# Adjacency-biased attention on one core: the scores of one unit and the reciprocals of a burst change places

**Trace summary.** How to read it: one execution, slowest core, us unless ns; L and a number is a source line. 1 busy time by engine, 2 the same in 40 slices (tenths; PEclk the granted TensorE clock), 3 DMA queues, 4 the chain that set the end, 5 groups by cost and what they waited for, 6 DMA issues and landing times.

```text
span 3162.6 us, 77046 instructions
## 1 busy us (share of the span) xinstructions
PE 2812.3 (89%) x22848; PEld 2163.0 (68%) x22848; DVE 2503.6 (79%) x4512; ACT 2046.1 (65%) x3665; POOL 2473.2 (78%) x3190
## 2 busy tenths in 40 slices
PE   4799898989989899898998989989899898999887
PEld 3676676766767677676776757767677676777655
DVE  3588887888778888788887888878888788888895
ACT  2466665667656766567665776656766567666673
POOL 0688787878878888788887888878888788888894
PEclk7899999999999999999999999999999999999999
DMA  7486466664666556565566656666465655666433
GB/s 243 140 218 174 135 180 193 173 177 140 171 185 180 171 152 179 170 191 161 143 196 175 174 161 175 179 170 181 139 191 177 182 170 141 184 189 169 128 99 125
DMA packets 290747, 536.22 MB, mean 170 GB/s; under 512 B 21984, under 2 KB 130528, under 8 KB 288224
## 3 DMA queue, kind: packets, MB, share of 16 engines
q1 hardware_dynamic: 290272, 530.67, 58.9%
HBM read 406.85 MB, written 123.73 MB: 168 GB/s over the span
## 4 chain that ended last, share of the span: by engine, by line
PE 63%; issue 12%; DVE 10%; DMA 6%; ACT 4%; POOL 2%; SPq 1%; DVEq 1%; ACTq 0%; POOLq 0%
PE ps L543 19%; PE ps L558 14%; PE ps L533 10%; PE ps L584 9%; PE ps L605 5%; PE ps L593 5%; DVE probT L773 4%; DMA x_ln<-in_x 4%; DVE neg_a L763 2%; ACT prob L657 2%; POOL tree L479 1%; DMA adj_sb<-in_adj 1%; DVE neg_sum L780 1%; ACT probT L666 1%; DVE o_hl L848 1%
## 5 line engine op out<-in xcount | busy, mean ns | idle before, releaser
L479 POOL TENSOR_TENSOR tree<-neg_a 128x512 f32<-128x512 f32 x1024 | 1336.9, 1306 | 609.0 <-DVE neg_max L763 560.5
L763 DVE CUSTOM_DVE_ANT_0 neg_a<-ps,adj_sb 128x1024 f32<-128x1024 f32 x1024 | 1246.1, 1218 | 278.6 <-PE ps L533 221.0
L657 ACT ACTIVATE prob<-neg_a,neg_max 128x1024 f32<-128x1024 f32 x1024 | 1179.5, 1152 | 386.5 <-DVE neg_max L763 308.2
L543 PE MATMUL ps<-ident,prob 128*128 128x128 f32 x8192 | 1166.7, 279 | 210.0 <-DVE probT L773 113.4
L543 PEld LDWEIGHTS ps<-ident,prob 128*128 128x128 f32 x8192 | 943.4, 142 | 491.8 <-DVE probT L773 199.3
L773 DVE COPY probT<-ps 128x512 f32<-128x512 f32 x1024 | 699.9, 683 | 198.7 <-PE ps L558 193.9
L666 ACT COPY probT<-ps 128x512 f32<-128x512 f32 x1024 | 597.4, 583 | 376.8 <-PE ps L543 308.0
L484 POOL TENSOR_TENSOR tree<-tree 128x256 f32<-128x256 f32 x1024 | 757.6, 740 | 0.1
L533 PE MATMUL ps<-k_stack,q_stack 128*128 128x512 f32 x2048 | 685.2, 416 | 63.6 <-issue 46.0
L492 POOL TENSOR_TENSOR leaf<-tree 128x128 f32<-128x128 f32 x1024 | 475.9, 465 | 0.1
L558 PE MATMUL ps<-probT,v_sb 128*32 128x256 f32 x8192 | 472.8, 383 | 0.0
(11 more groups left out here) (50 smaller groups left out, 1511.3 us busy)
## 6 DMA issues: line engine op xcount, KB each, us to landing
adj_sb<-in_adj SPq DMA_DIRECT2D x256, 512.0 KB, 3.8
q_stack<-q_split SPq DMA_DIRECT2D x256, 256.0 KB, 6.5
k_stack<-k_split SPq DMA_DIRECT2D x128, 512.0 KB, 10.4
x_ln<-in_x SPq DMA_DIRECT2D x128, 256.0 KB, 4.1
w_proj<-w_split SPq DMA_DIRECT2D x64, 512.0 KB, 5.1
k_split<-kf SPq DMA_DIRECT2D x64, 512.0 KB, 3.5
q_split<-qf SPq DMA_DIRECT2D x64, 512.0 KB, 3.5
o_split<-o_hl SPq DMA_DIRECT2D x128, 256.0 KB, 5.4
```

Source lines behind the costliest of these rows:

```text
L479: pool.tensor_tensor(tree[:, u % 2, :], neg_a[:, u % 2, 0:512], neg_a[:, u % 2, 512:1024], ALU.add).then_inc(s_tree1, 1)
L543: mm = pe.transpose(ps[:, 4 + half, c * P:(c + 1) * P], prob[:, u % 2, (4 * half + c) * P:(4 * half + c + 1) * P], ident[:])
L657: act.activation(prob[:, u % 2, :], neg_a[:, u % 2, :], ACT.Exp, bias=neg_max[:, n % 2, u % PAIR:u % PAIR + 1], scale=-1.0, accum_out=row_ ...
L763: dve.tensor_tensor_reduce(neg_a[:, u % 2, :], ps[:, 2 * (u % 2):2 * (u % 2) + 2, :].rearrange("p h m -> p (h m)"), adj_sb[:, tile % 2, :] ...
```

**Old kernel.**

- time, median of 3 (us): 3162.64 (3158.86 to 3162.88)
- profiled execution: its own time, and its span (us): 3164.39, 3162.6
- busy share: TensorE, VectorE, GpSimd, ScalarE: 89%, 79%, 78%, 65%
- idle TensorE time before the transposes (L543), all 1024 units (us): 210.0
- VectorE waiting for a burst (L773 for L558), in total (us): 193.9
- GpSimd waiting for a maximum (L479 for L763), in total (us): 560.5
- TensorE wait for VectorE's copy in the transposes of u+2, one layernorm burst, at 1471.56 us: 0.93
- mean granted TensorE clock: 0.973 of full speed

**Task.**

```python
def _L0_gnn_ref(x, spatial_encoding, edge_encoding, Wq, Wk, Wv, Wo):
    ...
    bias = (spatial_encoding + edge_encoding)[:, None]
    a = jnp.einsum('bhnd,bhmd->bhnm', q, k) * scale + bias
    row_nonzero = jnp.any(a != 0, axis=-1, keepdims=True)
    a = jnp.where(row_nonzero, a, -jnp.inf)
    p = jax.nn.softmax(a, axis=-1)
    p = jnp.where(jnp.isnan(p), 0.0, p)
    o = jnp.einsum('bhnm,bhmd->bhnd', p, v)
    o = o.transpose(0, 2, 1, 3).reshape(B, N, D)
    return o @ Wo.T
h = jnp.maximum(_layernorm(x, axis=-1), 0.0)
x = x + _L0_gnn_ref(h, adj, adj, L0_gnn_Wq, L0_gnn_Wk, L0_gnn_Wv, L0_gnn_Wo)
```

**Modification.** TensorE issues the scores of u+4 at the head of slot u+1, ahead of the transposes of u+1, where they stood at the head of slot u+2; VectorE's bias and maximum of u+4 go with them, ahead of its copy of u+1. VectorE's four operations on reciprocals go from slot u+1, where they stood ahead of the copy of u+1, to slot u, ahead of the copy of u. ScalarE's and GpSimd's lists are as they were.

```diff
@@ scores_in(u, pieces)
     if beside_product(u):
         ahead = [u + LEAD], [u + LEAD + 1]
+    elif beside_product(u - 1):
+        ahead = [u + LEAD + 1], []
     else:
-        ahead = [] if beside_product(u - 1) else [u + LEAD], []
+        ahead = [] if beside_product(u - 2) else [u + LEAD], []
     return [units_of(pieces, units) for units in ahead]
@@ VectorE, slots_of
                         bias_and_max(b, w)
                     for n in product_at(0, u, pieces):
                         sum_leaves(b, n, 1)
-                    for n in product_at(1, u, pieces):
                         reciprocals(b, n)
                     for n in product_at(-3, u, pieces):
                         sum_leaves(b, n, 0)
```

**Effect.** Slower: a run takes 0.90% more time than it did.

The change made the kernel slower: 3190.60 us, the median of 5 runs (3186.48 to 3199.47), against 3162.88 us for the kernel before in the same job (5 runs, 3158.86 to 3168.71). The ratio is 1.0090, with a 95% interval of 1.0069 to 1.0111, so about 28 us more. The profiled execution took 3189.86 us, its span 3188.1 us, at a granted TensorE clock of 0.972 of full speed (0.973 before). The clock is a small part of the difference: in both traces there are stretches in which the granted clock is 0.50 of full speed (1.2 GHz for 2.4), and summed over the trace the clock not granted is worth 83.9 us before and 89.0 us after.

What follows compares the result with a forecast made beforehand. TensorE was taken to bound the kernel just after a burst. Waits of 0 to 6 us in ordinary bursts and -4 to +8 us in those without side work summed to about 3 us more: 3166 us, range 3147 to 3182.

Steps and rivals of the forecast that it cites:

- The reciprocals fit where they go: In slot u, ahead of the copy of u: VectorE idles 1.67 us there, the four operations took about 1.6 us.
- The price of the early maximum: Copy of u+1 ends at 1519.71, wanted at about 1519.73: 0 to 0.05 us wait per burst, 0 to 6 us overall.
- Where slot u+1 has little side work: Three bursts of sixteen: copy of u+1 waits some 0.5 us, partly given back; 24 bursts, -4 to +8 us.
- The early maximum buys nothing: TensorE's 0.86 us wait before the transposes of u+4 stays, hanging on ScalarE's evacuation of the side piece at 1521.51.
- The strongest way to the other side: Bursts bound by ScalarE and VectorE gain 0.1 us per burst on average, giving 3150 us; faster by over 0.2% had 0.29.

**Why the prediction was wrong.**

**The measured outcome and its main cause.** The change made the kernel 0.9% slower, about 28 us (3190.6 against 3162.9). VectorE's copies of transposed probabilities, which TensorE's next transposes need, came late behind the work put ahead of them. About half of the loss is the new place of the reciprocals, ahead of VectorE's copy of u, whose end TensorE needs for the transposes of u+1. It shows at one burst in sixteen, at unit 64: TensorE's wait for that copy went from 0.34 to 2.03 us, and the interval to the next burst grew by 1.69 us in the median, 13.5 us over the 8 batches. The change with that burst left as before took 3175.4 us against 3160.6. Moving the reciprocals alone, in every burst, took 3191.4 us, and at unit 64 alone 3183.2.

The other half, about 15 us, isn't at unit 64. By the traces it belongs in the main to the early maximum, which stands ahead of the copy of u+1; no run isolates it, as with early scores and the reciprocals just behind the copy of u both stood ahead of that copy, and the kernel took 3242.7 us.

**"The reciprocals fit where they go": this step failed.** It set the four operations' time in the old place, 1.6 us, against VectorE's wait of 1.67 us for the burst, both read from one burst, and so put the reciprocals at no cost. Two things were wrong with that.

- The operations aren't as long in the new place. From the first of them to the start of the copy of u it is 2.5 us at unit 88 (2.04 to 4.56 us after the burst's start), against 1.5 us in the old place (1516.80 to 1518.28 us). The difference is the last multiply: GpSimd is at work when it starts in the new place, and was idle when it started in the old one (for 3.10 us, up to 1520.98 us). The last multiply went from 468 to 1360 ns in the mean. In 127 of 128 bursts it started while a GpSimd operation ran and ended 0.27 to 0.30 us after it; before, 14 of 128 did. The 0.76 us by which the copy of u is late would alone cost 0.1 to 0.3 us per ordinary burst, as the kernel with only the reciprocals moved showed; in the change the 0.46 us of early scores hide it.
- The wait of 1.67 us isn't there in every burst. At unit 64 GpSimd also does the Newton steps of the next layernorm (iterations for its reciprocal square roots), the maximum of u+3 waits 1.89 us for it, and the reciprocals start 1.2 us after the burst is over. There all of their 2.16 us, 4.83 to 6.99 us after the burst's start, stands ahead of the copy. At unit 72 of the kernel before, where GpSimd was idle from 1469.95 to 1472.72 us, the same four took 0.81 us from the first (1470.01) to the start of the next copy (1470.82), so by this estimate 0.8 us of it is the place and some 1.35 us GpSimd. With the Newton steps moved four units earlier, the extra 1.69 us at unit 64 was gone (0.06 left); and in the last batch, which has no Newton steps, the interval grew by 0.07 us with the multiply at 1.47 us.

**The price of the early maximum: right in kind, too small in size.** The prediction had the maximum of u+4 ahead of the copy of u+1 cost 0 to 0.05 us in an ordinary burst. In the trace the transposes of u+2 took 1.13 us for 1.04, and the ordinary intervals grew by 0.06 to 0.10 us in the median at nine of the sixteen places, some 6 us over 8 batches by these medians. Where slot u+1 has little side work it said some 0.5 us, in part given back. At unit 80 it was 0.54 (the copy of u+1 began 6.90 us after the burst's start, not 6.33), 4.4 us over 8 batches; at unit 72 it was given back (-0.08). A term was missing: this maximum is the first to read a new tile of the adjacency, and where that tile's DMA is late, its wait now holds the copy of u+1. In the first batch at unit 24 TensorE's wait went from 1.72 to 4.61 us by it, and with the granted clock at 0.50 behind it the interval grew by 4.56 us.

**"The early maximum buys nothing": it held.** TensorE's wait before the transposes of u+4 in the period of unit 88 stayed (0.87 us, 0.86 before), behind the same evacuation. The strongest way to the other side, a gain of 0.1 us per burst, showed at unit 0 alone (-0.12).

**The sum.** The forecast of 3166 us had 0 to 6 us for the ordinary bursts, -4 to +8 us for those with no side work (middles of 3 and 2 us, said as about 3 together), and nothing for the reciprocals. The 13.5 us at unit 64 were the largest missing term. The early maximum was put at some 3 us, where about 15 us are left with unit 64 as before. Of these the traces place 6 in the ordinary bursts, 4.4 at unit 80 and 4.6 in one burst at unit 24; why the intervals at units 16 and 24 grow by 0.2 and 0.5 us in the median in the other batches stays open.

**What to carry to other kernels.**

A gap of an engine measured in one period isn't the gap of every period: before work is put into it, look for the periods in which the engine arrives late, since the work then stands ahead of what another engine waits for. The same goes for an operation moved ahead of a copy: whatever it waits for in any period, a DMA too, the copy then waits for as well. A duration read in one place holds in another only if the engines that disturb it do the same there; ask what GpSimd does in the new place before moving small VectorE operations. And where a change has two parts, check whether one hides the cost of the other: here the early scores hide the late copy of u in ordinary bursts, and the reciprocals alone are no better than both parts together.

**What the runs showed of the hardware.**

Two of VectorE's four small float32 operations between SBUF tensors, those with two tensor inputs (the 128x256 multiply and the 128x8 operation ahead of it), never ended inside the GpSimd operation during which they started, in 127 bursts of 128. The reciprocal, with one input, took 0.18 to 0.20 us whatever GpSimd did. The 128x256 multiply took 0.42 us with GpSimd idle and 1.46 us when it started just behind the start of GpSimd's 1.28 us operation; the 128x8 comparison of the maxima took 0.12 us at its shortest and 0.78 us at unit 64 next to GpSimd. That comparison, with one tensor input, ended inside GpSimd's operation in 22 bursts of 127 and about 0.03 us behind its end in most others. The copy of the transposed probabilities from PSUM was not touched: 674 to 693 ns after the change, 682 in the mean, 683 before. The Trainium skill, page "SBUF — State Buffer", section "SBUF: two separate sides", calls VectorE's and GpSimd's shared ports "an **exclusive lock**, not a bandwidth split", held for a whole instruction, for VectorE operations in a two-port mode or, against a GpSimd operation that reads SBUF, with two SBUF inputs. The trace agrees: the multiply ended 0.27 to 0.30 us after GpSimd's operation, whenever it had started within it.

It also goes the other way: GpSimd's last halving (L494), queued behind the multiply, has 483 ns in the mean after the change and 465 before.

TensorE's granted clock can fall behind such a wait. With the reciprocals moved at unit 64 alone, TensorE idled 2.45 us there. In four of eight batches the clock was then 0.50 of full speed (1.2 GHz), and in three of the four the next four transposes took 1.11 us instead of 0.66. In three others, with the same idle time, it stayed at 1.00.
